# A four-layer mixed kernel: halves of the cosine attention on GpSimd, logarithms tile by tile, values laid out by head

### What is the reference?

```python
x = x + cosine_attention(layernorm(x), adj, W)          # layer 0, graph part
x = x + experts_top2_of_8(layernorm(x), ...)            # layer 0, 256 -> 1024 -> 256
x = x + neighbour_mean(layernorm(x), adj, ...)          # layer 1, first 64 neighbours
x = x + latent_attention_and_experts(layernorm(x), ...) # layer 1, 8 heads, 16 experts, top 4

# cosine_attention
Wh = h @ W.T
norms = jnp.linalg.norm(Wh, axis=1, keepdims=True)
sim = Wh @ Wh.T / (norms * norms.T + 1e-8)
alpha = softmax(where(adj > 0, sim, -inf), axis=1)
out = alpha @ Wh

# the part of latent attention that the change touches
q_c, q_r = split(rmsnorm(x @ w_dq) @ w_uq)              # 64 + 32 a head
k_c, v = split(rmsnorm(c_kv) @ w_ukv)                   # 64 + 64 a head
q, k = concat(q_c, rope(q_r)), concat(k_c, rope(k_r))   # k_r is shared by the heads
o = softmax(q @ k.T / sqrt(96)) @ v
```

### Which lines change?

In the cosine attention the group loop is written out in full. The quotient and the exponential are written in place into the PSUM tile of the dot products, so TensorE may reuse the tile once the mask has been applied. Logarithms are made one tile at a time, two tiles ahead, under one table set that holds both functions. GpSimd makes both halves, from four buffers of masked values. The sum of a group is added to x before the tile that follows, and TensorE waits for it chunk by chunk. In `split_weights` the scaling by the norm weights moves from VectorE to GpSimd. In the stage of the heads the values are ordered by head and then by token tile, so the run of one head in one partition is 4160 bytes; the stores of the keys' rotary rows come first, and the stores of values follow each part as before. Every ScalarE block that needs a function names its table set by hand at its start (five more places beside the two shown).

```diff
@@ -146,20 +146,22 @@
                 act.wait_ge(scaled, i + 1)
                 act.activation(hi, raw[i][:, :, :], ACT.Copy, scale=WS).then_inc(hi_done, 1)
 
+        @block.gpsimd
+        def _(pool):
+            for i, (src, sc, hi, lo) in enumerate(items):
+                pool.wait_ge(loaded[i], 16 if sc is None else 32)
+                if sc is None:
+                    pool.engine_nop().then_inc(scaled, 1)
+                    continue
+                if sc.shape[1] == 1:
+                    last = pool.tensor_scalar(raw[i][:, :, :], raw[i][:, :, :], scale[i][:, 0:1], None, ALU.mult)
+                else:
+                    for k in range(src.shape[1]):
+                        last = pool.tensor_scalar(raw[i][:, k, :], raw[i][:, k, :], scale[i][:, k:k + 1], None, ALU.mult)
+                last.then_inc(scaled, 1)
+
         @block.vector
         def _(dve):
...
@@ -493,22 +496,20 @@
 
 def cosine_attention(nc, x, wh_hi, wh_lo, whT_hi, whT_lo, norm_row, norm_col, adjT, h_slots):
 
-
-    NB, LAG, RB, BATCH = 8, 6, 4, T // 2
+    NB, LAG, DB, RB, EB, AHEAD = 8, 6, 4, 4, 4, 2
+    TILES = G * T
     with ExitStack() as ctx:
         s = Scope(nc, ctx, "cos_")
-        log_den = s.sb("log_den", [P, T, GN])
         eps = s.sb("eps", [P, 1])
+        log_den = [s.sb(f"log_den{i}", [P, GN]) for i in range(2)]
         rec = [s.sb(f"rec{i}", [P, GN]) for i in range(RB)]
-        sim = [s.sb(f"sim{i}", [P, GN]) for i in range(2)]
-        ex = [s.sb(f"ex{i}", [P, GN]) for i in range(2)]
-        em = [s.sb(f"em{i}", [P, GN]) for i in range(2)]
+        em = [s.sb(f"em{i}", [P, GN]) for i in range(EB)]
         e_hi = [s.sb(f"e_hi{i}", [P, GN], F16) for i in range(NB)]
         e_lo = [s.sb(f"e_lo{i}", [P, GN], F16) for i in range(NB)]
         inv = s.sb("inv", [P, TG])
         zeros = s.sb("zeros", [P, 2 * D], F16)
         zeros_set, cleared = s.sem("zeros_set"), s.sem("cleared")
-        dots = [s.ps(f"dots{i}", [P, GN]) for i in range(4)]
+        dots = [s.ps(f"dots{i}", [P, GN]) for i in range(DB)]
         out = [s.ps(f"out{i}", [P, 512]) for i in range(TG)]
         dots_done, eps_set, log_done, rec_done, sim_done, ex_done, em_done, hi_done, lo_done, out_done, inv_done, added = (
             s.sem(n) for n in ("dots", "eps", "log", "rec", "sim", "ex", "em", "hi", "lo", "out", "inv", "added"))
@@ -524,148 +525,109 @@
         @block.tensor
         def _(pe):
...
+            def scores(u):
+                g, c = u // T, u % T
+                if u >= DB:
+                    pe.wait_ge(em_done, u - DB + 1)
+                cc, gg = slice(c * P, (c + 1) * P), slice(g * GN, (g + 1) * GN)
                 for k in range(KD):
...
+                    last = matmul3(pe, dots[u % DB][:, :], whT_hi[:, k, cc], whT_lo[:, k, cc],
                                    whT_hi[:, k, gg], whT_lo[:, k, gg], k == 0, k == KD - 1)
                 last.then_inc(dots_done, 1)
...
+            def weigh(u):
+                g, c = u // T, u % T
                 pe.wait_ge(lo_done, u + 1)
...
                 for q in range(TG):
+                    if c == 0 and g:
+                        pe.wait_ge(added, TG * (g - 1) + q + 1)
                     qq = slice(q * P, (q + 1) * P)
...
+                    pe.matmul(out[q][:, 0:D + 1], lhsT=e_hi[u % NB][:, qq], rhs=wh_hi[:, c, 0:D + 1], start=c == 0, stop=False)
+                    pe.matmul(out[q][:, 0:D], lhsT=e_hi[u % NB][:, qq], rhs=wh_lo[:, c, :], start=False, stop=False)
+                    last = pe.matmul(out[q][:, 0:D + 1], lhsT=e_lo[u % NB][:, qq], rhs=wh_hi[:, c, 0:D + 1], start=False, stop=c == T - 1)
                 last.then_inc(out_done, 1)
...
+            for u in range(TILES):
+                scores(u)
+                if u >= LAG:
+                    weigh(u - LAG)
+            for u in range(TILES - LAG, TILES):
+                weigh(u)
         @block.scalar
         def _(act):
...
+            def logarithm(u):
+                g, c = u // T, u % T
+                if u >= 2:
+                    act.wait_ge(rec_done, u - 1)
+                act.activation(log_den[u % 2][:, :], norm_row[:, g * GN:(g + 1) * GN], ACT.Ln, scale=norm_col[:, c:c + 1],
+                               bias=eps[:, :]).then_inc(log_done, 1)
+
+            def inverse(u):
+                if u >= RB:
                     act.wait_ge(sim_done, u - RB + 1)
                 act.wait_ge(log_done, u + 1)
...
+                act.activation(rec[u % RB][:, :], log_den[u % 2][:, :], ACT.Exp, scale=-1.0).then_inc(rec_done, 1)
+
+            def expo(u):
                 act.wait_ge(sim_done, u + 1)
...
+                act.activation(dots[u % DB][:, :], dots[u % DB][:, :], ACT.Exp).then_inc(ex_done, 1)
+
+            act.preload_act_table_set("natural_log_exp_and_others")
             act.wait_ge(eps_set, 1)
...
+            for u in range(AHEAD):
+                logarithm(u)
+                inverse(u)
+            for u in range(TILES):
+                if u + AHEAD < TILES:
+                    logarithm(u + AHEAD)
+                expo(u)
+                if u + AHEAD < TILES:
+                    inverse(u + AHEAD)
+
+        @block.gpsimd
+        def _(pool):
+            for u in range(TILES):
+                pool.wait_ge(em_done, u + 1)
+                if u >= NB:
+                    pool.wait_ge(out_done, u - NB + 1)
+                pool.tensor_copy(e_hi[u % NB][:, :], em[u % EB][:, :]).then_inc(hi_done, 1)
+                pool.wait_ge(hi_done, u + 1)
+                pool.tensor_tensor(e_lo[u % NB][:, :], em[u % EB][:, :], e_hi[u % NB][:, :], ALU.subtract).then_inc(lo_done, 1)
         @block.vector
         def _(dve):
             dve.memset(eps[:, :], SIM_EPS).then_inc(eps_set, 1)
             dve.memset(zeros[:, :], 0.0).then_inc(zeros_set, 1)
...
+            def similarity(u):
                 dve.wait_ge(rec_done, u + 1)
                 dve.wait_ge(dots_done, u + 1)
...
+                dve.tensor_tensor(dots[u % DB][:, :], dots[u % DB][:, :], rec[u % RB][:, :], ALU.mult).then_inc(sim_done, 1)
+
+            def mask(u):
+                g, c = u // T, u % T
                 dve.wait_ge(ex_done, u + 1)
...
+                if u >= EB:
+                    dve.wait_ge(lo_done, u - EB + 1)
+                dve.tensor_tensor(em[u % EB][:, :], dots[u % DB][:, :], adjT[:, c, g * GN:(g + 1) * GN], ALU.mult).then_inc(em_done, 1)
             def add(g):
                 dve.wait_ge(out_done, T * g + T)
                 for q in range(TG):
+                    t = TG * g + q
                     dve.reciprocal(inv[:, q:q + 1], out[q][:, D:D + 1]).then_inc(inv_done, 1)
...
+                    dve.wait_ge(inv_done, t + 1)
+                    dve.scalar_tensor_tensor(x[:, t, :], out[q][:, 0:D], inv[:, q:q + 1], x[:, t, :], ALU.mult,
+                                             ALU.add).then_inc(added, 1)
+
+            for u in range(TILES):
+                if u % T == LAG and u > T:
+                    add(u // T - 1)
+                similarity(u)
+                if u >= 1:
+                    mask(u - 1)
+            mask(TILES - 1)
             add(G - 1)
...
@@ -1403,6 +1367,7 @@
 
     @block.scalar
     def _(act):
+        act.preload_act_table_set("sqrt_and_others")
         act.wait_ge(var_done, 1)
         act.activation(std[:, :], var[:, :], ACT.Sqrt).then_inc(std_done, 1)
         act.wait_ge(var2_done, 1)
@@ -1629,19 +1594,18 @@
                     for j in range(4):
                         sp.dma_start(rotary(4 * half + j, n), part[j * ROPE:(j + 1) * ROPE, :]).then_inc(rope_stored, 16)
 
+            store_keys_rope(range(HEADS))
             sp.wait_ge(v_ones, 1)
+            sp.wait_ge(v_lo, T)
             for i in range(2 * PAIRS):
                 p, names = i // 2, ((Q_HI, Q_LO), (K_HI, K_LO))[i % 2]
                 sp.wait_ge(lo_done, G * (i + 1))
                 for n, part in zip(names, parts[i % 2]):
                     for j in range(2):
                         sp.dma_start(flat(2 * p + j, n), part[j * UP:(j + 1) * UP, :]).then_inc(stored[i % 2], 16)
-                sp.wait_ge(v_lo, T)
-                sp.dma_start(v[i][:, :, :] if i < 2 else v_dram[i], V[:, :, i, :]).then_inc(v_stored, 16)
+                sp.dma_start(v[i][:, :, :] if i < 2 else v_dram[i], V[:, i, :, :]).then_inc(v_stored, 16)
                 if i in (2, 4):
                     store_rope(i // 2 - 1)
-                elif i in (3, 5):
-                    store_keys_rope(range(2 * i - 6, 2 * i - 2))
             sp.wait_ge(kr_stored, 16 * 2 * HEADS)
             for b in range(2):
                 sp.wait_ge(stored[b], 16 * 4 * PAIRS)
...
@@ -1690,7 +1654,7 @@
 
             for t in range(T):
                 act.wait_ge(v_made, t + 1)
-                act.activation(V[:, t, :, UP:2 * UP], prod[t % NB][:, :].rearrange("p (h d) -> p h d", h=HEADS),
+                act.activation(V[:, :, t, UP:2 * UP], prod[t % NB][:, :].rearrange("p (h d) -> p h d", h=HEADS),
```

(62 more changed lines are left out.)

### What did one profiled run look like?

The page is one execution under the profiler, slowest core; times in us unless marked ns, Lnnn a source line. Parts: engine busy times, 40 slices in busy tenths (PEclk is TensorE's granted clock), DMA queues, the critical chain, the costliest instruction groups (busy, mean ns, idle before and its releaser), DMA issues. The chain is left out here.

```text
span 2156.9 us, 44081 instructions
## 1 busy us (share of the span) xinstructions
PE 1761.1 (82%) x15589; PEld 1119.3 (52%) x15589; DVE 1413.6 (66%) x2766; ACT 1225.6 (57%) x2245; POOL 516.7 (24%) x487
## 2 busy tenths in 40 slices
PE   5478885458888865958649999999999986599997
PEld 4235553247777712824216666666666654355554
DVE  5546557437777697566447777777777744687886
ACT  3388884046556462034318888888888871333332
POOL 0000000410000060002306666666666640000000
PEclk9689996579999996969859999999999986699998
DMA  8030000346665320030960212101101000000001
GB/s 350 5 112 1 0 0 1 108 150 207 215 209 195 117 76 17 1 75 1 197 135 24 62 43 63 41 5 38 41 15 28 2 2 1 0 0 0 0 0 39
DMA packets 104699, 138.98 MB, mean 64 GB/s; under 512 B 34984, under 2 KB 87280, under 8 KB 101104
## 3 DMA queue, kind: packets, MB, share of 16 engines
q1 hardware_dynamic: 99280, 116.09, 17.8%
q10 hardware_dynamic: 2208, 12.63, 2.2%
q0 software_dynamic: 3072, 8.39, 1.2%
HBM read 101.77 MB, written 30.98 MB: 62 GB/s over the span
## 5 line engine op out<-in xcount | busy, mean ns | idle before, releaser
L1929 POOL TENSOR_TENSOR att_p_lo<-att_prob,att_p_hi 128x512 f16<-128x512 f32 x342 | 394.6, 1155 | 292.9 <-ACT att_p_hi L1905 281.7
L1943 DVE TENSOR_REDUCE att_part<-att_probe 128x1 f32<-128x512 f32 x488 | 336.8, 690 | 172.2 <-PE att_probe L1840 172.2
L1904 ACT ACTIVATE att_prob<-att_score 128x512 f32<-128x512 f32 x342 | 204.6, 598 | 64.4 <-PE att_score L1832 26.8
L1859 PE MATMUL att_out<-a1m_v,att_p_hi 128*128 128x65 f16 x2048 | 238.6, 193 | 0.6 <-POOL att_p_lo L1929 0.6
L1861 PE MATMUL att_out<-a1m_v,att_p_lo 128*128 128x65 f16 x2048 | 238.0, 194 | 0.0
L1860 PE MATMUL att_out<-a1m_v,att_p_hi 128*128 128x64 f16 x2048 | 236.6, 191 | 0.0
L1859 PEld LDWEIGHTS att_out<-a1m_v,att_p_hi 128*128 128x128 f16 x2048 | 192.0, 97 | 61.9 <-POOL att_p_lo L1929 0.9
L1860 PEld LDWEIGHTS att_out<-a1m_v,att_p_hi 128*128 128x128 f16 x2048 | 189.9, 97 | 57.1
L1905 ACT ACTIVATE att_p_hi<-att_score 128x512 f16<-128x512 f32 x342 | 203.2, 594 | 0.0
L1830 PE MATMUL att_score<-a1m_qk 97*128 97x512 f16 x512 | 195.3, 381 | 4.4 <-DMA a1m_qk<-att_rows 4.4
L1831 PE MATMUL att_score<-a1m_qk 96*128 96x512 f16 x512 | 194.7, 380 | 0.0
(11 more groups left out here) (460 smaller groups left out, 4563.7 us busy)
## 6 DMA issues: line engine op xcount, KB each, us to landing
e_raw<-in_L_ffn_W SPq DMA_DIRECT2D x46, 1024.0 KB, 5.9
adj_raw<-in_adj SPq DMA_DIRECT2D x16, 1024.0 KB, 6.4
a1m_qk<-qk_dram ACTq DMA_DIRECT2D x12, 768.0 KB, 7.4
qk_dram<-a1h_part SPq DMA_DIRECT2D x24, 256.0 KB, 5.2
h_slots<-cos_zeros SPq DMA_DIRECT2D x23, 256.0 KB, 3.3
e_rows<-h_slots SPq DMA_DIRECT2D x23, 256.0 KB, 5.1
y_slots<-e_y SPq DMA_DIRECT2D x23, 256.0 KB, 2.2
v_dram<-l_raw SPq DMA_DIRECT2D x6, 520.0 KB, 10.4
```

The costliest lines, as they stand in the source:

```text
L1859: pe.matmul(sums, lhsT=hi, rhs=v_hi_one, start=c == 0 and q == 0, stop=False, skip_group_check=True)
L1904: act.activation(prob[i % PB][:, :], bank[:, :], ACT.Exp).then_inc(prob_done, 1)
L1929: pool.tensor_tensor(p_lo[m % NB][:, :], prob[i % PB][:, :], p_hi[m % NB][:, :], ALU.subtract).then_inc(pool_low, 1)
L1943: dve.tensor_reduce(part[r // T % 2][:, r % T // G, r % G:r % G + 1], bank[:, :], AXF, ALU.max).then_inc(reduced, 1)
```

### How long did it take before?

| | |
|---|---|
| time, median of 3 runs | 2154.93 us (2151.66 to 2157.36) |
| the profiled execution: its time, its span | 2158.62 us, 2156.9 us |
| TensorE busy | 1761.1 us, 82% |
| VectorE busy | 1413.6 us, 66% |
| ScalarE busy | 1225.6 us, 57% |
| GpSimd busy | 516.7 us, 24% |
| mean granted TensorE clock | 0.894 |

### What was expected?

The prediction took TensorE to bind the cosine attention after the change and transfers to bind the heads stage. Its sum was 2155 - 39 (cosine attention) - 30 (heads stage) - 3 (weight scaling) = 2083 us, range 2055 to 2115.

### Faster or slower?

Faster: a run takes 3.0% less time than it did.

The changed kernel takes 2089.43 us (median of 4 runs, 2086.99 to 2093.52) beside 2155.54 us for the kernel before: ratio 0.9698, 95% interval 0.9684 to 0.9712, 66 us less. The profiled spans are 2088.7 and 2156.9 us, 68.2 us apart.

| stretch | before | after | less |
|---|---|---|---|
| up to the cosine attention | 129.4 | 129.0 | 0.4 |
| cosine attention | 213.4 | 174.0 | 39.4 |
| from there to the normalization of the latent attention | 583.7 | 581.0 | 2.7 |
| that normalization, with the weights | 33.7 | 32.0 | 1.7 |
| latents and heads, to the first attention score | 163.6 | 138.4 | 25.2 |

A forecast was written before the change was run, and what follows sets the result against it.

The forecast's parts named there:

- the value stores: Heads stage of layer 1: at 4160-byte runs each of eight takes about 1.6 us in place of 4.6, 24 us in all.
- The cosine attention: Layer 0: TensorE should bind after the change, 2.6 us a tile, 166 us for 64 tiles; stage 174 us, 39 less.
- 8 us beside them: Cosine attention of layer 0: some 8 us of start, seams and tail added to TensorE's 166 us.
- The reason given for it: Cosine attention: ScalarE, busy 181 of 213 us, sets the pace; 72 logarithms in batches of eight stop the softmax.
- Giving the halves to GpSimd: Cosine attention: both halves leave ScalarE and VectorE, one part of the 39 us; VectorE falls from three passes to two.
- GpSimd's price: Cosine attention: subtraction 1.155 us, copy about 1.1 us, 2.3 us a tile with the handover; must stay below 2.6 us.
- The heads stage: Layer 1: transfers bind; longer runs of the value stores and early key stores together give 30 us less.
- the early key stores: Heads stage of layer 1: they fill idle queues, for another 6 us.
- The weights: Weight scaling moved off VectorE: six long passes 1.9 us, short ones about as much; perhaps 3 us of the path.
- The tables elsewhere: Table loads outside the cosine attention: hidden by waits already, so nothing gained.
- The strongest way to the other side: Cosine attention: GpSimd at 4.4 us a tile, VectorE in its way; stage 285 us, kernel about 2194; slower: chance 0.04.

### Why was the prediction right, and where it was not?

The forecast was 2083 us, in a range of 2055 to 2115, against 2155 before; 2089.4 us was measured. The main cause of the 66 us: TensorE no longer stands still in the cosine attention (39.4 us of the profile's 68.2), because ScalarE no longer stops for table loads and batches of logarithms and because VectorE, when a group ends, adds its sums first and frees the accumulators one by one: TensorE's waits for x at the group seams fell from 23.7 us to none. The second cause: the value stores go out in runs of 4160 bytes rather than 260 (22 us).

- **The cosine attention: 39 us forecast, 39.4 measured, and TensorE binds as said.** The stage was forecast at 174 us, from 2.6 us of TensorE a tile and 8 us beside them; it took 174.0 us, at one tile every 2.61 us, with TensorE waiting 3.3 us in all instead of 35.9. Its granted clock rose from 0.92 to 0.99 as the waits went, so its products kept it busy for 169.8 us instead of 177.5; the forecast had counted on full clock.
- **The reason given for it was only half of it.** The prediction had ScalarE, with its pauses for the logarithms, as what sets the pace. It had no term for what the old order cost at the seams between groups, where VectorE adds four finished accumulators to x before TensorE may write them again. Changed step by step from the old kernel, the stage went 213.4, 196.4 with the table sets named by hand (18 loads become one), 190.6 with each logarithm made two tiles ahead, 178.0 with the group's sum added ahead of the next tile and released chunk by chunk, 176.2 with the tiles kept in PSUM and the loop written out, 174.0 with the halves on GpSimd. So in this order reloads were 17.0 us, batches 5.8, seams 12.6, the PSUM tiles and the loop 1.8 (never tried alone), the halves 2.2. In another order the shares are others. Put alone on the old kernel, the new seams took 7.2 us off the stage. With the tables by hand (196.4), spreading the logarithms alone gave 5.8 us; the new seams, tiles and loop alone gave 5.3; both together gave 20.2. So neither the pauses nor the seams were the cause by themselves: each hid what the other cost. The three things that the prediction named, logarithms, table loads and halves, come to 25.0 of the 39.4 us in the order above, and logarithms and tables together made the kernel 24 us faster and no more. That the forecast met 39.4 all the same is owed to its reckoning the new stage from TensorE's own work, and to luck: the change also held the new seams, which its account of the gain did not use. The trace before had shown them: TensorE's wait for x at three seams, 23.7 us, was its longest in the stage.
- **Giving the halves to GpSimd was listed as part of the gain; it is next to none once the logarithms are spread.** With them back on ScalarE and VectorE the kernel took 2092.4 us, ratio 0.9690 against 0.9698. ScalarE then has 149 us of work in 176, and what it needed was not less work but no stops. While the logarithms stay in batches the same move is worth 9.3 us of the stage (191.1 to 181.8): TensorE waits 5.0 us for x at the seams with the halves on ScalarE and VectorE, and not at all with them on GpSimd. The trace before could have told: 181 us of ScalarE's work less 23 us of table loads is 2.5 us a tile, under TensorE's 2.6.
- **GpSimd's price was set too high, to no harm.** The subtraction took 1.158 us, as the row of the later attention had it; the copy, put at 1.1 us, took 0.61, and the pair with its handover 1.85 us rather than 2.3. The Trainium skill, in "GPSIMD Engine Reference", section "4.1 Engine selection", has GpSimd about twice as slow as VectorE for two inputs and near line rate for one. The traces agree: the subtraction took 1.158 us against VectorE's 0.684, which is 1.7 times, and the copy 0.61 us, where ScalarE had taken 0.62.
- **The heads stage: 30 us forecast, 25.2 measured.** The mechanism holds. With the values alone put back in runs of 260 bytes the kernel took 22 us more (24 forecast), and its rate fell to about 100 GB/s in the slices of the value stores. The Trainium skill, in "DMA: Bandwidth & Descriptors", section "Specifications", asks for at least 512 bytes in a transfer for full rate; the traces agree as far as runs of 260 and 4160 bytes can tell: 17,536 packets under 512 bytes and slices down to about 105 GB/s before, 1,152 such packets and slices of 163 to 341 GB/s in the body of the stage after. The mis-sized term is the early key stores, 6 us forecast, 3.2 left for them and for all else in that stretch, and even that is not clear of noise: the five kernels with the old layout and order took 160.6 to 166.7 us for the stretch, the one with the old layout and the new order 160.4. The early stores filled a gap, but the queues stood idle again for some 8 us until the first part was made. Why not more came of it wasn't tried.
- **The weights: 3 us forecast, 1.7 measured.** VectorE's 3.7 us of scaling left its queue, but its loop ahead of them ended 1.1 us later than before, counted from the stage's start, and it then waited 0.4 us for ScalarE. The 1.1 us are instructions of VectorE that ran longer while GpSimd scaled. Of the following rows (start us, us) the first two are of the kernel before, the others of the changed one:

```profile
934.20 0.17 DVE L1374 TENSOR_SCALAR a1n_var<-a1n_kept 128x16 f32<-128x16 f32 x1
935.15 0.73 DVE L1388 TENSOR_SCALAR a1n_stage<-x,a1n_mean,a1n_rstd 128x256 f32<-128x256 f32 x2
...
891.68 0.63 DVE L1338 TENSOR_SCALAR a1n_var<-a1n_kept 128x16 f32<-128x16 f32 x1
893.10 1.20 DVE L1352 TENSOR_SCALAR a1n_stage<-x,a1n_mean,a1n_rstd 128x256 f32<-128x256 f32 x2
891.60 7.06 POOL L157 TENSOR_SCALAR a1w_raw<-a1w_raw,a1w_scale 128x512 f32<-128x512 f32 x6 [1.29 <-DMA a1w_scale<-in_L_ffn_w_kvnorm]
```

- **The tables elsewhere: nothing forecast, nothing found.** Naming the sets by hand alone shortened the cosine stage by 17.0 us and the kernel by 16.
- **The strongest way to the other side, GpSimd at 4.4 us a tile, did not come near:** a tile's halves took 1.85 us, and VectorE's mask beside them took 0.68 us as before.

### What carries over to other kernels?

When an engine off the bottleneck pauses in a pipeline, read what the bottleneck engine waits for, and not the pauses alone: here the six tiles of lag bridged most pauses, and much of the price fell due at the group seam, where a late VectorE held four accumulators at once. Ask at each seam where in the queue of the releasing engine the release stands, and release in pieces; a few moved lines were worth 12.6 us of the stage with the pauses gone, and 7.2 with them in place. And when two repairs feed one wait, try them apart and together: 5.8 and 5.3 us alone were 20.2 together, so the value that a run gives to one of them holds only for what it was tried on. For stores, lay a buffer out so that each descriptor's run is long, even where that scatters the writes that fill it: ordering values by head cost the engines nothing (0.597 and 0.686 us for each write, before and after).

### What did the runs show of the hardware?

- A table load took 1.283 us and the next activation began 0.02 us behind it, as ScalarE's timeline of the kernel before shows around one batch (start us, us); a pause is therefore 8.4 us, and 5.8 without its loads.

```profile
139.88 1.28 ACT L567 ACT_TABLE_LOAD   x1
141.18 5.75 ACT L567 ACTIVATE cos_log_den<-g_norm_row,cos_eps,g_norm_col 128x512 f32<-128x512 f32 x8
146.94 1.28 ACT L575 ACT_TABLE_LOAD   x1
148.24 0.63 ACT L575 ACTIVATE cos_rec<-cos_log_den 128x512 f32<-128x512 f32 x1
```

  The Trainium skill, in "ScalarE: Activation LUTs", section "What ACT_TABLE_LOAD costs", has the same 1283 ns and adds 1380 ns of drain; no such drain shows here, and the measurement decides.
- Logarithm and exponential from the one set took the same time as from two, 0.80 and 0.62 us for 128x512.
- GpSimd's per-partition scaling is dear: six passes over the weights took 6.9 us there, 1.169 us each, against 0.393 us on VectorE, three times as much, while its copy of 128x512 took 0.61 us.
- An exponential read from and written to PSUM took 0.581 us, against 0.621 us from SBUF to SBUF.
- GpSimd's scaling of the weights slowed VectorE beside it: an instruction of 0.17 us took 0.47 to 0.63 in all five kernels with that scaling on GpSimd. In the cosine attention GpSimd's copy and subtraction did not: VectorE's mask took 0.681 us with and without them.
